# Scatter of the expert outputs: y in two fp32r parts in place of three bfloat16 parts, the transposed one-hot matrix as fp32r

### What is the reference?

```python
def _L0_ffn_ref(x, Ws, bs, W1, b1, W2, b2):
    B, S, D = x.shape
    E = Ws.shape[1]
    N = B * S
    k = int(CAPACITY_FACTOR * N / E)
    xf = x.reshape(N, D)
    route_prob = jax.nn.softmax(xf @ Ws + bs, axis=-1).T
    route_vals, routes = jax.lax.top_k(route_prob, k)
    xin = xf[routes]
    h = jax.nn.gelu(jnp.einsum('ekd,edf->ekf', xin, W1) + b1[:, None, :])
    out = jnp.einsum('ekf,efd->ekd', h, W2) + b2[:, None, :]
    out = out * route_vals[..., None]
    final = jnp.zeros((N, D), dtype=x.dtype).at[routes.reshape(-1)].add(out.reshape(-1, D))
    return final.reshape(B, S, D)
...
x = x + _L0_xattn_ref(ctx_1024, _layernorm(x, axis=-1), ...)
x = x + _L0_ffn_ref(_layernorm(x, axis=-1), ...)
x = x + _L1_xattn_ref(_layernorm(x, axis=-1), ctx_1024, ...)
x = x + _L1_ffn_ref(_layernorm(x, axis=-1), ...)
```

### What does the change do?

`ST` becomes fp32r. It is twice as large then and is spread over four places: tiles 0 to 3 in `ST_0`, on the half of `region` where it lay before and on the place after it, tiles 4 and 5 on `z_hi` and `z_lo`, tiles 6 and 7 over the freed `crow` and behind it. y is split in two fp32r parts in place of three bfloat16 parts.

```diff
-        region = sb("region", [P, 2 * T * E0 * P // 2])
+        with ExitStack() as before:
+            region = before.enter_context(nc.sbuf_tensor("region", [P, T * E0 * P], F32))
+        sb("region_low", [P, TB * E0 * P])
+        ST_0 = sb("ST_0", [P, TB, E0, P], F32R)
...
-        crow = sb("crow", [64 + 3, H, B, J], BF16)
+        with ExitStack() as before:
+            crow = before.enter_context(nc.sbuf_tensor("crow", [64 + 3, H, B, J], BF16))
+        ST_6 = sb("ST_6", [P, E0, P], F32R)
+        ST_7 = sb("ST_7", [P, E0, P], F32R)
...
-        ST = part_of(T * E0 * P // 2, T * E0 * P // 2, "p (t e s) -> p t e s", BF16, t=T, e=E0)
...
-        y3 = sb("y3", [P, P])
-        yp = sb("yp", [P, 2, 3, P], BF16)
+        yp = sb("yp", [P, 2, 2, P], F32R)
...
-        z_hi = sb("z_hi", [P, N], F32R)
-        z_lo = sb("z_lo", [P, N], F32R)
+        z_both = sb("z_both", [P, 2 * N], F32R)
+        z_hi, z_lo = z_both[:, 0:N], z_both[:, N:2 * N]
...
+        def ST(t):
+
+            if t < TB:
+                return ST_0[:, t]
+            if t < TB + 2:
+                return z_both[:, N * (t - TB):N * (t - TB) + N].rearrange("p (e s) -> p e s", e=E0)
+            return (ST_6 if t == TB + 2 else ST_7)[:]
...
-                a.activation(ST[:, t].rearrange("p e s -> p (e s)"), bank16(3 + t % 2), ACT.Copy)\
+                a.activation(ST(t), bank16(3 + t % 2).rearrange("p (e s) -> p e s", e=E0), ACT.Copy)\
                  .then_inc(ST_ready, 1)
...
                 for t in range(T):
-                    for part in range(3):
-                        ins = mm(bank(3 + t // 4, P * (t % 4), P), ST[:, t, e, :], yp[:, e % 2, part, :],
+                    for part in range(2):
+                        ins = mm(bank(3 + t // 4, P * (t % 4), P), ST(t)[:, e, :], yp[:, e % 2, part, :],
                                  start=(e == 0 and part == 0 and t % 4 == 0), stop=(e == E0 - 1),
                                  skip_group_check=True)
...
                 link(v.tensor_copy(yp[:, s, 0], y2[:]))
-                link(v.tensor_tensor(y3[:], y2[:], yp[:, s, 0], ALU.subtract))
-                link(v.tensor_copy(yp[:, s, 1], y3[:]))
-                v.tensor_tensor(yp[:, s, 2], y3[:], yp[:, s, 1], ALU.subtract).then_inc(yp_ready, 1)
+                v.tensor_tensor(yp[:, s, 1], y2[:], yp[:, s, 0].bitcast(F32), ALU.subtract).then_inc(yp_ready, 1)
```

### Where does the old version spend its time?

The page is one execution under the profiler, slowest core; times in us unless marked ns, Lnnn a source line. Parts: engine busy times, 40 slices in busy tenths (PEclk is TensorE's granted clock), DMA queues, the critical chain, the costliest instruction groups (busy, mean ns, idle before and its releaser), DMA issues.

```text
span 251.1 us, 4596 instructions
## 1 busy us (share of the span) xinstructions
PE 233.8 (93%) x1648; PEld 173.1 (69%) x1651; DVE 178.6 (71%) x549; ACT 120.7 (48%) x241; POOL 109.8 (44%) x131
## 2 busy tenths in 40 slices
PE   7999999999997568999899989999999999999984
PEld 2765788888994224567899866566777777777752
DVE  1797988998628887950655576879699875565574
ACT  2089554744447900355533445354455545545440
POOL 7178489589930002049300022202065566767710
PEclk9999999999999999999999999999999999999999
DMA  4909180000029500000000000000000000001001
GB/s 122 317 14 293 39 337 0 1 4 0 0 44 389 241 0 0 3 0 3 0 4 3 0 0 4 0 1 0 3 0 0 0 4 0 0 0 44 0 1 42
DMA packets 5355, 12.00 MB, mean 48 GB/s; under 512 B 565, under 2 KB 4181, under 8 KB 4693
## 3 DMA queue, kind: packets, MB, share of 16 engines
q1 hardware_dynamic: 5185, 11.19, 12.9%
q10 hardware_dynamic: 148, 0.52, 0.5%
HBM read 11.16 MB, written 0.52 MB: 47 GB/s over the span
## 4 chain that ended last, share of the span: by engine, by line
PE 73%; DVE 16%; POOL 5%; issue 3%; ACT 2%; DVEq 0%; POOLq 0%; ACTq 0%
PE ps L1149 6%; PE ps L1151 6%; PE ps L1150 6%; PE ps L788 5%; PE ps L1067 4%; PE ps L1027 4%; PE ps L1197 3%; PE ps L1182 3%; PE ps L1194 3%; PE ps L1195 3%; PE ps L941 3%; PE ps L1058 3%; DVE cmp L1427 3%; PE ps L1048 2%; PE ps L904 2%
## 5 line engine op out<-in xcount | busy, mean ns | idle before, releaser
L555 POOL TENSOR_TENSOR hw_lo<-hw,hw_hi 128x512 fp32r<-128x512 f32 x28 | 35.8, 1296 | 30.6 <-ACT hw_hi L764 30.6
L775 ACT ACTIVATE region<-ps 128x512 f32<-128x512 f32 x34 | 20.2, 597 | 34.7 <-PE ps L1151 34.6
L1646 DVE TENSOR_TENSOR hw<-region,ps 128x512 f32<-128x512 f32 x32 | 21.4, 685 | 16.6 <-PE ps L1182 13.6
L788 PE MATMUL ps<-ones 128*128 128x512 bf16 x118 | 31.8, 404 | 1.0 <-POOL ones L426 1.0
L1633 DVE TENSOR_TENSOR region<-region,ps 128x512 f32<-128x512 f32 x34 | 23.1, 681 | 3.6 <-PE ps L1151 2.3
L764 ACT ACTIVATE hw_hi<-hw 128x512 fp32r<-128x512 f32 x32 | 19.2, 624 | 1.8 <-DVE hw L1646 1.8
L941 PE MATMUL ps<-U,region 128*128 128x128 f32 x160 | 19.2, 275 | 0.2 <-ACT region L639 0.2
L788 PEld LDWEIGHTS ps<-ones 128*128 128x128 bf16 x118 | 11.0, 102 | 11.5 <-issue 2.8
L941 PEld LDWEIGHTS ps<-U,region 128*128 128x128 f32 x160 | 18.7, 192 | 0.4 <-issue 0.4
L509 POOL TENSOR_TENSOR region<-region,rc 128x1024 f32<-128x1024 f32 x8 | 15.4, 1920 | 8.1 <-DVE rc L1358 5.5
L450 POOL TENSOR_SCALAR veps<-mv 128x4 f32<-128x4 f32 (+2 forms) x7 | 1.6, 236 | 39.0 <-DVE mv L1255 35.1
(11 more groups left out here) (284 smaller groups left out, 576.7 us busy)
## 6 DMA issues: line engine op xcount, KB each, us to landing
w1s<-in_w_dram SPq DMA_DIRECT2D x1, 2048.0 KB, 7.9
w2s<-in_w_dram SPq DMA_DIRECT2D x1, 2048.0 KB, 12.9
dn<-in_down_dram SPq DMA_DIRECT2D x1, 1088.0 KB, 8.9
gs<-in_gate_dram SPq DMA_DIRECT2D x1, 1088.0 KB, 4.9
us<-in_up_dram SPq DMA_DIRECT2D x1, 1088.0 KB, 7.2
wk<-in_w_kv_dram SPq DMA_DIRECT2D x1, 512.0 KB, 4.4
wqT<-in_wq_t_dram SPq DMA_DIRECT2D x1, 512.0 KB, 8.2
xs<-in_x_dram ACTq DMA_DIRECT2D x1, 512.0 KB, 7.1
```

The lines of the kernel that those rows point to most:

```text
L555: g.tensor_tensor(hw_lo[:, n % 3, :], hidden(n), hw_hi[:, n % 3, :].bitcast(F32), ALU.subtract)\
L775: a.activation(sg[:, n % 2, :], bank(n % 2), ACT.Silu).then_inc(sg_ready, 1)
L788: mm(bank(b), ones16[:], ones16[:].unsqueeze(1).broadcast_to([P, 4, P]), start=True, stop=True)
L1646: v.tensor_tensor(hw[:, m % NHW, :], hu[:, n % NHU, :], bank(4 + m % 2), ALU.mult).then_inc(hw_ready, 1)
```

### What were the times without the change?

| what | before |
|---|---|
| time, median of 3 runs | 252.71 us (252.34 to 253.88) |
| profiled execution: its time | 252.8 us |
| profiled execution: span | 251.1 us |
| PE busy | 233.8 us (93%) |
| DVE busy | 178.6 us (71%) |
| ACT busy | 120.7 us (48%) |
| POOL busy | 109.8 us (44%) |
| PE's share of the chain that ended last | 73% |
| L1067 (scatter) on PE | x192, 12.1 us busy |
| granted TensorE clock | 1.0 |

### What happened to the run time?

Slower: a run takes 0.72% more time than it did.

| | before | after |
|---|---|---|
| time, median of 6 runs | 252.9 us (252.34 to 253.88) | 254.72 us (254.33 to 255.26) |
| span of the profiled execution | 251.1 us | 252.9 us |
| PE busy | 233.8 us | 237.1 us |
| DVE busy | 178.6 us | 174.5 us |

The ratio is 1.0072, with a 95% interval from 1.0051 to 1.0093: slower by some 1.8 us, or 0.7%.

What follows compares the result with a forecast made beforehand. The prediction took PE to bound the expert stage, its chain of waits gapless from 124 to 142 us except twice through DVE. Scatters +3.4 and vector operations -1.1 gave +2.3, so 255.0 us, range 250.0 to 259.0.

Steps and rivals of the forecast that it cites:

- The pace: Expert scatter on PE: a 128-column fp32r matmul was taken to need 110 ns, against 56 ns for bfloat16.
- dear way: Expert scatter: each fp32r matmul costs a whole f32 product, two records or 237 ns; scatter 3.8 us, time about 271 us.
- cheap way: Expert scatter: fp32r records keep bfloat16's 56 ns, eight scatters save 3.6 us; with the 1.1, time 248.0 us.
- The sum of the scatters: Eight expert scatters on PE: 1.76 us each in place of 1.34, +0.42 per scatter, +3.4 us over eight.
- The shorter vector chain: Before the first and last scatter: two DVE operations, 0.57 us with gaps, leave the chain twice, -1.1 us.
- The copies of ScalarE: Transposed copies on ScalarE: they keep their 1024 elements and should keep their time.

Runs made afterwards that it cites:

- run 256: Not a label: "in one run 256 columns" means the changed kernel with 256 moving columns per scatter matmul in place of 128; 256.32 us in one run.

### Why was the prediction right?

**The main cause.** The kernel became 1.8 us slower, since a scatter matmul with an fp32r weight tile of 128 columns, which is loaded anew for every matmul, goes through only every 109 ns, against 56 ns for a bfloat16 matmul with its load. Eight fewer matmuls per expert did not make up for it: one expert's scatter went from 24 x 56 ns = 1.34 us to 16 x 109 ns = 1.74 us. It was shown from three sides. With the third part left out and bfloat16 kept, the stage of the experts, from the first output product to the end of the last scatter, took 21.32 us, against 25.63 before and 27.63 after; so one part fewer, with its two vector operations, is worth -4.31 us, and the types cost +6.31. With 64 of the 128 weight columns the changed kernel's pace fell from 109 to 60 ns, with the moving side unchanged. With 256 moving columns in place of 128 it rose only from 109 to 119 ns, so neither the moving side nor the output sets it.

The Trainium skill, page "TensorE: Matmul & The Clock Gate", section "LDWEIGHTS (loading the stationary operand)", gives the load as the number of columns over 1.2 in ns, whatever the number of rows. Worked out as an estimate, that is 107 ns for 128 columns and 53 ns for 64; the traces agree for 128, with a pace of 109 ns. For 64 they show 60 ns, which only bounds the load from above, since a bfloat16 matmul with 128 moving columns takes 56 ns here too and the moving side may set it. The section "Weight-path perf modes — Fast Weight Load (FWL) and DoubleRow" of that page says that a full load of 128 columns is made faster by the compiler unless its type is FP32. The traces agree in effect: the bfloat16 load lasts 98 ns and the fp32r load, which they name f32, lasts 192.

**The pace.** The prediction took 110 ns from neighbours, as no fp32r matmul of this width was in the trace before: an f32 transpose took 110 ns, and an f32 product with only 8 moving columns took 100 ns a record, which points to the load. It measured 109. The prediction spoke of weights that are new for each pair of parts, but counted a load for each of the 16 matmuls, and so does the trace: 128 load records for 128 matmuls. Its f32 record of 118 to 119 ns was that of the hidden product; the eight f32 records of the output product took 0.89 us, 111 ns each, so its dear way would have been 222 to 237 ns a matmul. Neither that nor the cheap way, the 56 ns of bfloat16, came.

**The sum of the scatters.** It had +0.42 us for each of eight, +3.4. Measured were +0.40 for each of the six in the middle, +0.49 for the first and +0.27 for the last, +3.16 together. The last is the small one because it followed a wait before, which added 0.17 us to it (1.51 against 1.34), and follows none now.

**The shorter vector chain.** It had -1.1 us, 0.57 at each of two places. The waits measured -0.56 and -0.54, so the size was right. At the first scatter so was the reason: with two such operations put back they took 0.58 us of the chain there. At the last scatter the reason was only half right, and the match of 0.54 with 0.57 is in part luck: the scatter ahead of it became 0.40 us longer and covers most of the vector chain, and with the two operations put back only 0.12 us of waiting and 0.22 us of a slower start showed there. At the old pace of 56 ns, with the operations gone, 0.41 us of waiting stayed.

**The copies of ScalarE.** They were expected to keep their time with a destination twice as wide, and did: 1033 ns before, 1039 and 1026 after.

**The total.** +2.3 us was forecast, 255.0 us, and 254.72 measured, +1.8. The forecast added to 252.71 us, the median of three runs; that of six is 252.9, which hides 0.2 of the 0.5 us between the two differences. The stage itself gave +2.00, and the rest of the program -0.2. The prediction gave a little more chance to slower by over 1% (0.46) than to within 1% (0.42); its own sum was +0.9%, and +0.7% came.

### What carries over to other kernels?

Where TensorE loads new weights for one or a few short matmuls, count the loads by the width of their type before counting the moving columns: a change from three bfloat16 parts to two fp32r parts saves a third of the matmuls and nearly doubles the price of each. Look in the trace for a line with the same width of weight type, the same number of weight columns and very few moving columns; its pace shows about what the load costs. Here it was 100 ns, and the new form took 109. If fp32r must be used with 128-column weights, widen the moving side where the algorithm allows it: in one run 256 columns cost 119 ns where 128 cost 109. Here both parts of y meet the same weight tile, and each has a load of its own; whether one load could serve both, no run tried.

### What did the runs show of the hardware that was not expected?

- **A scatter that starts after a wait is slower than one in a running stream**: 2.00 against 1.74 us in fp32r, and in bfloat16 1.51 against 1.34 us with 24 matmuls and 1.07 against 0.89 us with 16. A removed wait gives back this too. What the time goes into, no run shows.
- **One vector operation before the first scatter took 0.45 to 0.8 us more than its sisters, and which one it was differed.** In the kernel before, the multiplication by the routing value took 1.04 us, and 0.29 for the next expert; it was long too in the changed kernel (1.07) and with the third bfloat16 part left out (1.04). With half of the weight columns it took 0.32 us and the cast behind it 0.68, against 0.23; so it was with twice the moving columns and with the two operations put back. Where the cast was the long one, the pair took 0.3 us less. In each case the long operation ended just after GpSimd's last subtraction of the weight split. Timelines of GpSimd and VectorE, the kernel before:

```profile
115.72 5.79 POOL L541 TENSOR_TENSOR up_lo<-us,up_hi 128x272 fp32r<-128x272 f32 x8
```

```profile
120.56 1.04 DVE L1482 TENSOR_SCALAR y<-y,pv 128x128 f32<-128x128 f32 x1
```

GpSimd ends at 115.72 + 5.79 = 121.51 us and the vector operation at 121.60. With half of the weight columns these are 121.80 and 121.87 us. It looks as if VectorE were held by GpSimd's work, for 0.45 to 0.8 us on the chain. No run here changed GpSimd's work, and ScalarE's last copy to `ST` overlaps the long operation too (120.60 to 121.68 us in the kernel before, so it ends 0.08 us after it); the cause is not shown.
